# Layer 0 feed-forward on one core: weight turning and products in one block, down weights made beside the first token block

**Profile.** One profiled execution on the slowest core, in us unless ns is written; L12 is line 12 of the kernel. 1 busy time (PEld: TensorE's weight loads), 2 busy tenths in 40 slices (PEclk: granted clock), 3 DMA queues, 4 the chain that ended last, 5 costly groups with the idle time before them and its releaser, 6 DMA issues. The chain is left out here.

```text
span 3701.0 us, 65212 instructions
## 1 busy us (share of the span) xinstructions
PE 3382.4 (91%) x21360; PEld 2610.0 (71%) x21360; DVE 2417.9 (65%) x4492; ACT 1571.7 (42%) x2875; POOL 1181.8 (32%) x854
## 2 busy tenths in 40 slices
PE   8999999999897999999985779999779999799997
PEld 6888888887666888888862435555368887488883
DVE  4666666666335565656555878887478887488873
ACT  4555555554334444444432326666233333333332
POOL 4011020200225666666642300000114445444444
PEclk9999999999998999999998879999879999899998
DMA  5000000010001000000000412221044442244431
GB/s 175 4 13 16 2 25 3 26 36 1 0 0 51 18 19 17 18 18 17 18 0 23 183 57 81 81 82 65 27 136 109 117 116 71 54 114 110 113 97 49
DMA packets 134112, 199.97 MB, mean 54 GB/s; under 512 B 23120, under 2 KB 78288, under 8 KB 133968
## 3 DMA queue, kind: packets, MB, share of 16 engines
q1 hardware_dynamic: 127888, 190.55, 16.6%
q0 software_dynamic: 6144, 8.39, 1.4%
HBM read 162.06 MB, written 36.57 MB: 54 GB/s over the span
## 5 line engine op out<-in xcount | busy, mean ns | idle before, releaser
L2118 DVE TENSOR_REDUCE l2h_half<-l2h_s 128x1 f32<-128x512 f32 x512 | 337.4, 686 | 50.2 <-PE l2h_s L2020 49.3
L2105 ACT ACTIVATE l2h_PT<-l2h_s 128x1024 f32<-128x1024 f32 x256 | 248.4, 1022 | 164.1 <-PE l2h_s L2030 164.0
L791 DVE TENSOR_REDUCE l0h_negtop<-l0h_sc 128x1 f32<-128x128 f32 (+7 forms) x256 | 193.1, 754 | 187.1 <-PE l0h_sc L687 183.5
L813 DVE TENSOR_TENSOR l0h_PTL<-l0h_tp,l0h_PTH 128x512 fp32r<-128x512 f32 (+3 forms) x384 | 200.6, 550 | 125.3 <-ACT l0h_PTH L869 122.5
L869 ACT ACTIVATE l0h_PTH<-l0h_tp 128x512 fp32r<-128x512 f32 (+3 forms) x384 | 175.4, 496 | 220.3 <-PE l0h_tp L698 220.1
L2020 PE MATMUL l2h_s<-l2h_K,l2h_Q 128*128 128x512 f32 x512 | 217.9, 462 | 23.9 <-DMA l2h_K<-l_split 20.5
L879 ACT ACTIVATE l0h_probs<-l0h_sc,l0h_negtop 128x128 f32<-128x128 f32 (+7 forms) x256 | 190.7, 745 | 115.5 <-DVE l0h_negtop L791 114.5
L159 POOL TENSOR_TENSOR XN<-XN,n_rstd 128x512 f32<-128x512 f32 x24 | 29.9, 1268 | 570.0 <-DVE n_rstd L140 570.0
L765 POOL TENSOR_TENSOR l0a_wq_lo<-l0a_wq,l0a_wq_hi 128x256 fp32r<-128x256 f32 x15 | 11.1, 739 | 608.8 <-ACT l0a_wq_hi L853 608.8
L713 PE MATMUL l0h_cx<-l0h_PTH,l0a_VH 128*128 128x256 f32 (+1 forms) x640 | 183.2, 286 | 17.2 <-DVE l0h_PTL L813 17.2
L698 PE MATMUL l0h_tp<-ident,l0h_probs 128*128 128x128 f32 x1152 | 177.5, 276 | 20.8 <-DVE l0h_PTL L813 20.8
(11 more groups left out here) (449 smaller groups left out, 9911.7 us busy)
## 6 DMA issues: line engine op xcount, KB each, us to landing
l3p_decb<-l_decays SPq DMA_DIRECT2D x128, 256.0 KB, 4.4
l3p_w<-L_w SPq DMA_DIRECT2D x34, 512.0 KB, 3.6
l2h_Q<-l_split SPq DMA_DIRECT2D x64, 256.0 KB
l2h_K<-l_split SPq DMA_DIRECT2D x64, 256.0 KB
l3p_prow<-l_decays SPq DMA_DIRECT2D x128, 128.0 KB, 3.1
l_split<-l2q_hi SPq DMA_DIRECT2D x16, 512.0 KB, 4.0
l_split<-l2q_lo SPq DMA_DIRECT2D x16, 512.0 KB, 3.8
l3p_wgu<-L_ffn_w_gate_up SPq DMA_DIRECT2D x32, 256.0 KB, 4.8
```

The lines of the kernel that those rows point to most:

```text
L791: dve.reduce_max(negtop[:, i % 4:i % 4 + 1], sc[s % 2][:, 0:(t + 1) * P], AX_X, negate=True).then_inc(top_ready, 1)
L813: dve.tensor_tensor(PTL[part], tp[n % 2][:, 0:m * P].rearrange("p (m n) -> p m n", m=m), PTH[part].bitcast(F32), ALU.subtract).then_inc(pt ...
L2105: act.activation(PT[:, b, kb, :], s2[kb % 2][:, :], ACT.Exp, scale=L2_SCALE).then_inc(exped, 1)
L2118: dve.reduce_max(half[:, b, t, z:z + 1], bank(slot_of(i))[:, :], AX_X).then_inc(s1_read, 1)
```

**Old kernel.**

| | us |
|---|---|
| median of 3 runs | 3699.46 |
| lowest, highest | 3696.17, 3703.63 |
| the profiled execution, its own time | 3702.74 |
| its span in the profile | 3701.0 |
| PE, DVE, ACT, POOL busy | 3382.4, 2417.9, 1571.7, 1181.8 |
| mean granted TensorE clock (1 is full) | 0.961 |

**Task.**

```python
def _L0_ffn_ref(input, SU_ug, SU_dp, Wscale_ug, Wscale_dp, W_up, W_gate, W_down):
    # fwht: normalized Walsh-Hadamard transform over the last dimension
    x = fwht(x * SU_ug) / 64
    x_up   = x @ W_up.T   * (Wscale_ug[:1024] * 64)
    x_gate = x @ W_gate.T * (Wscale_ug[1024:] * 64)
    x = silu(x_gate) * x_up                      # 1024 wide
    x = fwht(x * SU_dp) / 64
    x = x @ W_down.T * (Wscale_dp * 64)          # back to 256
```

**Patch.** The two blocks become one, and the first token block is written out ahead of the loop, which now runs from 1. The eight turnings of the up and gate weights stay as they were. TensorE then waits until all eight low parts are made (`low` 8), turns the down weights through two banks used in turn, and goes on to the products. ScalarE copies those four banks out before it allows the products' first Silu. VectorE does the butterfly steps, the scaling and the low parts of the down weights between its `hid` products of the first token block; ScalarE makes their high parts in that block's steps 4 to 7. TensorE waits for the low parts of the down weights (`wdlo_ready`) in the first down products. `wdn` is now the raw weights' own tensor.

```diff
-        with Stage(nc, "l0w") as s2:
-            ...
-            with nc.Block() as block:
-                ...
-                    for i in range(L0_FC // 2):
-                        pe.wait_ge(low, i + 1)
-                        pe.matmul(acc[i][:, :], had[0][:, :], rawd[:, 2 * i:2 * i + 2, :], start=True, stop=True).then_inc(made, 1)
-                ...
+        wdn = rawd
+        bank = [st.ps(f"bank{i}") for i in range(8)]
+        gate, up, down, turn = bank[0:2], bank[2:4], bank[4:6], bank[6:8]
         with nc.Block() as block:
             @block.tensor
             def _(pe):
-                with pe.Fori(0, NJ) as j:
+                def block_of(j):
                     ...
                             if c == 0:
                                 pe.wait_ge(hlo_ready, j * L0_FC + f + 1 + 2)
+                                if isinstance(j, int):
+                                    pe.wait_ge(wdlo_ready, f // 2 + 1)
                     ...
+                ...  (the turning of up and gate, as before)
+                pe.wait_ge(low, 8)
+                for i in range(L0_FC // 2):
+                    if i >= 2:
+                        pe.wait_ge(wd_kept, i - 1)
+                    pe.matmul(turn[i % 2][:, :], had[0][:, :], rawd[:, 2 * i:2 * i + 2, :], start=True, stop=True).then_inc(wd_made, 1)
+                block_of(0)
+                with pe.Fori(1, NJ) as j:
+                    block_of(j)
             @block.scalar
             def _(act):
                     ...
                         if f > 0:
                             keep_high(j, f - 1)
+                        if isinstance(j, int) and f >= L0_FC // 2:
+                            i = f - L0_FC // 2
+                            act.wait_ge(wd_ready, i + 1)
+                            act.activation(wd_hi[:, 2 * i:2 * i + 2, :], wdn[:, 2 * i:2 * i + 2, :], ACT.Copy).then_inc(wdhi_ready, 1)
                     keep_high(j, L0_FC - 1)
+                ...  (the high parts of up and gate, as before)
+                for i in range(L0_FC // 2):
+                    act.wait_ge(wd_made, i + 1)
+                    act.activation(bf0[:, 2 * i:2 * i + 2, :], turn[i % 2][:, :].rearrange("p (i n) -> p i n", i=2), ACT.Copy).then_inc(wd_kept, 1)
+                act.sem_inc(silu_ready, 2)
+                block_of(0)
+                with act.Fori(1, NJ) as j:
+                    block_of(j)
             @block.vector
             def _(dve):
+                ...  (the low parts of up and gate, as before)
+                dve.sem_inc(hid_ready, 2)
+                dve.sem_inc(added, 1)
+                for f in range(L0_FC):
+                    hidden(0, f)
+                    if f < 3:
+                        fly(f)             # two 128x1024 operations
+                    elif f == 3:
+                        for i in range(L0_FC // 2):
+                            scale_down(i)  # two 128x256 scalings
+                    else:
+                        low_down(f - 4)    # waits for wdhi_ready, one 128x512 subtraction
+                add(0)
+                with dve.Fori(1, NJ) as j:
+                    for f in range(L0_FC):
+                        hidden(j, f)
+                    add(j)
```

More of the change, by code:

```diff
@@ L918, in l0_ffn @@
         wd_hi, wd_lo = st.sb("wd_hi", [P, L0_FC, D], F32R), st.sb("wd_lo", [P, L0_FC, D], F32R)
-        su_n = st.sb("su_n", [P, DC])
-        sd_n = st.sb("sd_n", [P, L0_FC])
+        su_n, sd_n = st.sb("su_n", [P, DC]), st.sb("sd_n", [P, L0_FC])
         rawd, su, sd, s_up, s_gate, s_down = raws.rawd, raws.su, raws.sd, raws.s_up, raws.s_gate, raws.s_down
-        with Stage(nc, "l0w") as s2:
[L923 to L931, removed]
-            with nc.Block() as block:
[L935 to L947, removed]
-                    for i in range(L0_FC // 2):
-                        pe.wait_ge(low, i + 1)
-                        pe.matmul(acc[i][:, :], had[0][:, :], rawd[:, 2 * i:2 * i + 2, :], start=True, stop=True).then_inc(made, 1)
[L952 to L997, removed]
@@ L999, in l0_ffn @@
+        neg = st.sb("neg", [P, P])
+        had = (raws.had, neg)
+        raw = k.XN[:, :, :].rearrange("p m (c n) -> p m c n", c=DC)
+        bf0 = st.sb("bf0", [P, L0_FC, D])
+        bf1 = st.sb("bf1", [P, L0_FC, D])
+        wdn = rawd
         hid = st.sb("hid", [P, 2, BANK])
@@ L1001, in l0_ffn @@
         sg = st.sb("sg", [P, 2, BANK])
-        up = [st.ps(f"up{i}") for i in range(2)]
-        gate = [st.ps(f"gate{i}") for i in range(2)]
-        down = [st.ps(f"down{i}") for i in range(2)]
+        bank = [st.ps(f"bank{i}") for i in range(8)]
+        gate, up, down, turn = bank[0:2], bank[2:4], bank[4:6], bank[6:8]
+        made, kept, had_ready, flown = st.sem("made"), st.sem("kept"), st.sem("had_ready"), st.sem("flown")
+        low, wd_made, wd_kept, wd_ready, wdhi_ready, wdlo_ready = (
+            st.sem(n) for n in ("low", "wd_made", "wd_kept", "wd_ready", "wdhi_ready", "wdlo_ready"))
         gate_ready, up_ready, silu_ready, hid_ready = st.sem("gate_ready"), st.sem("up_ready"), st.sem("silu_ready"), st.sem("hid_ready")
@@ L1026, in _ @@
                         mm.then_inc(down_ready, 1)
+                pe.wait_ge(had_ready, 1)
+                n = 0
+                for m in range(2):
+                    for half in range(2):
+                        for lo in range(0, L0_INTER, BANK):
+                            for c in range(DC):
+                                sign = 1 if half == 1 and c == 1 else 0
+                                mm = pe.matmul(bank[n][:, :], had[sign][:, :], raw[:, m, c, lo:lo + BANK],
+                                               start=(c == 0), stop=(c == DC - 1))
+                            mm.then_inc(made, 1)
+                            n += 1
+                pe.wait_ge(low, 8)
[6 more added lines that the diff above has]
+                    block_of(j)
             @block.scalar
@@ L1032, in keep_high, with block_of @@
                     act.activation(hid_hi[:, f, :], hid[:, f % 2, :], ACT.Copy).then_inc(hhi_ready, 1)
-                act.sem_inc(silu_ready, 2)
-                with act.Fori(0, NJ) as j:
+                def block_of(j):
                     for f in range(L0_FC):
@@ L1041, in _ @@
                             keep_high(j, f - 1)
+                        if isinstance(j, int) and f >= L0_FC // 2:
+                            i = f - L0_FC // 2
+                            act.wait_ge(wd_ready, i + 1)
+                            act.activation(wd_hi[:, 2 * i:2 * i + 2, :], wdn[:, 2 * i:2 * i + 2, :], ACT.Copy).then_inc(wdhi_ready, 1)
                     keep_high(j, L0_FC - 1)
+                act.wait_ge(had_ready, 3)
+                for n in range(8):
+                    m, half, q = n // 4, n // 2 % 2, n % 2
+                    act.wait_ge(made, n + 1)
+                    act.activation((wu_hi, wg_hi)[m][:, half, q * BANK:(q + 1) * BANK], bank[n][:, :], ACT.Copy,
+                                   scale=su_n[:, half:half + 1]).then_inc(kept, 1)
+                for i in range(L0_FC // 2):
[5 more added lines that the diff above has]
+                    block_of(j)
             @block.gpsimd
@@ L1053, in _, with fly @@
             def _(dve):
[L1054 to L1062, removed]
+                def fly(i):
+                    h = (1, 2, 4)[i]
+                    src, dst = (bf0, bf1) if i % 2 == 0 else (bf1, bf0)
+                    sv = src[:, :, :].rearrange("p (g t h) n -> p g t (h n)", t=2, h=h)
+                    dv = dst[:, :, :].rearrange("p (g t h) n -> p g t (h n)", t=2, h=h)
+                    dve.wait_ge(wd_kept, L0_FC // 2)
+                    wait(dve, flown, 2 * i)
+                    dve.tensor_tensor(dv[:, :, 0, :], sv[:, :, 0, :], sv[:, :, 1, :], ALU.add).then_inc(flown, 1)
+                    dve.tensor_tensor(dv[:, :, 1, :], sv[:, :, 0, :], sv[:, :, 1, :], ALU.subtract).then_inc(flown, 1)
@@ new lines, in scale_down, with low_down @@
+                def scale_down(i):
+                    dve.wait_ge(flown, 6)
+                    for f in (2 * i, 2 * i + 1):
+                        op = dve.tensor_scalar(wdn[:, f, :], bf1[:, f, :], sd_n[:, f:f + 1], None, ALU.mult)
+                    op.then_inc(wd_ready, 1)
+                def low_down(i):
+                    dve.wait_ge(wdhi_ready, i + 1)
+                    dve.tensor_tensor(wd_lo[:, 2 * i:2 * i + 2, :], wdn[:, 2 * i:2 * i + 2, :], wd_hi[:, 2 * i:2 * i + 2, :].bitcast(F32),
+                                      ALU.subtract).then_inc(wdlo_ready, 1)
@@ L1063, in _, with hidden, add @@
+                def hidden(j, f):
+                    dve.wait_ge(up_ready, j * L0_FC + f + 1)
+                    dve.wait_ge(silu_ready, j * L0_FC + f + 1 + 2)
+                    dve.wait_ge(hlo_ready, j * L0_FC + f + 1)
+                    dve.scalar_tensor_tensor(out=hid[:, f % 2, :], in0=up[f % 2][:, :], scalar=s_up[:, f:f + 1],
```

(15 more changed lines are left out.)

**Predicted.** The prediction took the feed-forward's token loop to be bound by TensorE. An earlier first gate product (10.5 us) and a full clock (2.5 us) gave 13 us: 3699.5 - 13 = 3686.5 us, range 3681 to 3692.5.

**Outcome.** The kernel needs nearly the same time, 0.21% less.

| | before | after |
|---|---|---|
| median of 14 runs each, us | 3702.57 | 3694.45 |
| lowest, highest | 3696.17, 3708.40 | 3687.55, 3699.32 |
| ratio after to before | | 0.9979, 95% interval 0.9970 to 0.9988 |
| the profiled execution's own time, its span | 3702.74, 3701.0 | 3696.46, 3694.6 |

The kernel is 8.1 us faster, and by the ends of the ratio's interval 4.4 to 11.1 us. The forecast was 13.

The account below looks back on a forecast made before the run.

Parts of the forecast that it names:

- The hole and the clock behind it: Layer 0's feed-forward: TensorE's 13.1 us idle stretch goes, first gate product 10.5 us earlier; full clock adds 2.5 us.
- the clock's term: First twelve products after TensorE's idle stretch: 2.8 us where they took 5.3, as the clock stays full; 2.5 us gained.
- The moved work fits beside the products: First token block: about 11.7 us of moved VectorE work beside 6.0 us of `hid` fits in some 22.4 us.
- Everything later moves forward whole: All stages behind layer 0's feed-forward: they start earlier by the full gain, 13 us.
- the sum: Whole kernel: 10.5 us from the earlier first gate product plus 2.5 us from the full clock, 13 us.
- The prediction's way to the other side: Feed-forward: written-out block and late loop entry stall instruction supply, butterflies delay `hid`, 13 us or more; 3700 to 3703 us.

**Why the prediction was right about the stage and wrong about the kernel.**

The main cause of the measured gain is that TensorE no longer waits for the down weights in layer 0's feed-forward; the main cause of its falling short is that layer 1's attention, untouched by the change, lost 5.3 us of it in the profile, 4.3 of them in four 4-column VectorE instructions that had to wait for GpSimd.

**The hole and the clock behind it: right, the clock's term too high.** The prediction said that TensorE stood idle for 13.1 us while VectorE made down weights, that the first gate product would start 10.5 us earlier, and that another 2.5 us would come from a clock that stays full. The granted clock between 937 and 950 us did go from 0.71 to 1.00. The size is read best between kernels whose turning of the weights began alike: in the profile of the changed kernel its first ten products ran at a granted clock of 0.73, and so they did in three other kernels that keep the hole. Counted from the first turning product, the first gate product came after 21.15 us with the change and after 31.91 to 32.24 in those three, so 10.8 to 11.1 us earlier. That is 0.3 to 0.6 more than forecast; TensorE had started while ScalarE was still at its fourth copy. The first twelve products took 2.9 us. The 5.3 us that stood for them before are what one execution showed; the other three kernels with the hole took 4.2 to 4.4, so the clock's term is worth 1.3 to 2.4 us and not 2.5. The whole feed-forward went from 172.2 us, and 172.5 to 172.8 in those three, to 160.6 us and, with one wait added in layer 1, 160.5: 11.7 to 12.3 us less.

**The moved work fits beside the products: right in effect, too low in price.** The prediction took 1.22 us for a butterfly, as it ran alone. Beside GpSimd it took 1.5 to 1.6 us on average, up to 2.31, and GpSimd's low part up to 2.06 us in place of 1.29. The prediction's 3.2 us for a step became 2.9, 3.4 and 4.5, by the starts of the first four `hid` products (946.21, 949.15, 952.53 and 957.01 us), so VectorE fell behind by more than the forecast 0.4 us a step. TensorE was still busy 19.97 of the 20 us in question, and the last low part was there at 967.83 us, 2.2 us before its first product, as forecast.

**"Everything later moves forward whole": this step failed.** The stages behind started 9.8 us earlier in the profile (11.7 less 1.9 by which the layer's attention ahead of it had ended later), and layer 1's attention took 810.0 us in place of 804.7. There, once a token block, VectorE's 4-column `shift` and GpSimd's 512-column key rotation `ks` start within 0.12 us of each other. In the kernel before, `shift` was first each time and took 0.16 us. In the changed kernel it was second four times, took 1.23 to 1.27 us, and ended as GpSimd's instruction ended. What tipped the order was a gap of 0.03 to 0.3 us in VectorE's issue at the first token block of a head, from the third head on. It made GpSimd's `rstd`, which `shift` waits for, late. `ks` stands behind `rstd` on GpSimd and also needs keys that ScalarE has swapped. Before, those keys were ready 0.01 us after `rstd` (1253.84 and 1253.83 us) and `ks` started 0.08 us after them; in the changed kernel they were ready 0.27 us ahead of it, and `ks` started at once.

The runs show that this order, and not the moved work, costs the time. With only the first token block written out, nothing moved, the kernel was slower by a ratio of 1.0039 (1.0026 to 1.0052), with 11 lost orders and 12.6 us more in layer 1's attention; with GpSimd made to wait for `shift` it was back at 0.9997. Long instructions and added time go together: 3, 4 and 11 of them, 1.1 us each, came with 4.0, 5.3 and 12.6 us. The changed kernel with that wait had a ratio of 0.9967, 12.2 us (7.4 to 17.0), where the sum said 13; the kernel before with it stayed at 0.9997. That the change alone (0.9979) and the change with the wait (0.9967) differ rests on the traces and on the two kernels with only the block written out, as the intervals of the first two overlap. The prediction's way to the other side named a stalled supply of instructions from the written-out block; VectorE's gaps may be of that kind, which no run shows, but they are 0.3 us at most, and the loss came through the order of two engines.

SBUF — State Buffer of the Trainium skill, section "SBUF: two separate sides", says that a VectorE operation with two SBUF inputs and a GpSimd operation that reads SBUF compete for one pair of ports: whichever of the two starts first "gets the pair for the whole instruction; the other fully blocks". The trace agrees: `shift` reads `mv` and `rstd` from SBUF and waited out `ks` whole, and the butterflies, which read two SBUF halves, grew longer beside GpSimd, while `hid`, which has one input in PSUM, kept its 0.74 us.

**How the gain divides.** With the one block but the butterflies ahead of the products, the feed-forward took 164.9 us where the turning began at full clock, and 165.7 where it began at the low one. So 6.8 to 7.4 us came from the one block, in which TensorE runs two and a half steps of products into the hole, and about 5 from VectorE's work beside them. In the whole kernel the first part has a ratio of 0.9987 (0.9978 to 0.9996) with layer 1's order kept and nothing measurable (0.9997) without.

**The range.** It was laid around a median of 3 runs, 3699.5 us; over 14 runs the kernel before has 3702.6. Of the miss of 8 us, 3 are that base. The other 5 are about what layer 1 lost in the profile (5.3 us), beside which the clock's term was up to 1.2 us too high; the interval of the measured gain, 4.4 to 11.1 us, doesn't allow a finer split.

What stays open: why written-out code ahead of it gives VectorE a gap in a later layer's loop. The gap is in all six profiles with the written-out block and in neither without it; no run moved code without changing it. The number of lost orders is known for one execution of each kernel. And the stages behind layer 1 moved by up to 4.6 us against each other between the two profiles, which nothing here explains.

**What to carry to other kernels.**

Filling a hole of TensorE, in which another engine prepares weights that are needed only later, gave 12 us of 172 in its own stage. The slow clock behind the hole belongs in the sum, read from more than one execution, as it gave 1.3 to 2.4 us here. But a gain of a few tenths of a per cent is as large as what a tuned loop elsewhere can lose when two engines start within tens of nanoseconds of each other: look there for pairs of VectorE and GpSimd instructions that start nearly together, a short one and a long one, and put the short one first with a wait. With such a wait layer 1's attention took 805.2 to 806.6 us in four kernels, 0.5 to 1.9 more than before (the gap included, where there was one), whatever stood ahead of it; without it 804.7 to 817.3.

**What the runs showed of the hardware that was not expected.**

- A 4-column VectorE instruction took 0.16 us when it started up to 0.12 us ahead of GpSimd's 1.27 us instruction, and 1.22 to 1.27 us when it started 0.01 to 0.06 us behind it; both read SBUF alone.
- Writing out one token block of a loop on three engines left that stage as long as it was (172.6 against 172.2 us) and cost 14.4 us in the kernel. In layer 1's attention VectorE had gaps of up to 0.3 us in its issue, and a wait that keeps the order of two instructions there took the loss back.
- The first products after an idle stretch of 2.9 us ran at a granted clock of 1.00 in two profiles (4.56 us for ten) and of 0.73 to 0.75 in six (6.08 to 6.26 us), with and without the change. TensorE: Matmul & The Clock Gate of the Trainium skill, "Part 1: The HAM clock gate", says that one kernel can show a different number of slow matmuls from run to run; the six against two are in line with it.
